# Recurrence over eight contexts: later context loads on GpSimd's queue, and squares, tiles, stores and the preparation placed anew

## The edit

From context 3 on, the raw contexts and their last tiles are loaded by GpSimd's queue instead of SyncE's. The stores of the results and the loads of the next first slots (h_next) go from SyncE's queue to ScalarE's. The squares, the tiles and the norms lie in other places of the rounds, with three new ones (w0, w5, w7). The first slots of batch elements 0 and 1 are read where they are made, in SBUF, and are written to DRAM by one DMA for the later ones. The small vectors and biases are loaded by GpSimd's queue. Buffers of the preparation are placed anew: two thirds of context 1 are loaded early and the last third behind the transposes of the hidden weights, whose raw load comes earlier. Lane 1 starts its first query and its rz part elsewhere.

```diff
-        wqkv_raw = unit[1][:].rearrange("p s d -> p (s d)").bitcast(F32)[:, 0:3 * DC * D].rearrange("p (j c d) -> p j c d", j=3, c=DC)
-        wqkv_s = whhT[:].rearrange("p a c m -> p (a c m)").rearrange("p (j i c d) -> p j i c d", j=3, i=2, c=DC)
+        in_unit1 = unit[1][:].rearrange("p s d -> p (s d)")
+        raw_at = [in_unit1.bitcast(F32)[:, j * DC * D:(j + 1) * DC * D].rearrange("p (c d) -> p c d", c=DC) for j in range(3)]
+        wqkv_raw = [raw_at[1], raw_at[2], raw_at[0]]
+        in_whhT = whhT[:].rearrange("p a c m -> p (a c m)")
+        w_qk = in_whhT[:, 0:16 * D].rearrange("p (j i c d) -> p j i c d", j=2, i=2, c=DC)
+        wqkv_s = [w_qk[:, 0], w_qk[:, 1], in_unit1[:, 18 * D:].rearrange("p (i c d) -> p i c d", i=2, c=DC)]
         wihT = unit[2][:].rearrange("p s d -> p (s d)")[:, 0:2 * DC * G3].rearrange("p (i c g) -> p i c g", i=2, c=DC)
-        wih_raw = words(ctxT[1])[:, 0:GC * D].rearrange("p (g d) -> p g d", g=GC)
+        wih_raw = words(ctxT[0])[:, 0:GC * D].rearrange("p (g d) -> p g d", g=GC)
         whh_halves = ctxT[1][:].rearrange("p c m -> p (c m)").rearrange("p (s d) -> p s d", d=D)
-        f32row = words(ctxT[0])[:, 0:2 * D].rearrange("p (i d) -> p i d", i=2)
+        f32row = in_whhT[:, 16 * D:20 * D].bitcast(F32).rearrange("p (i d) -> p i d", i=2)
         xr = scratch[:].rearrange("p n w -> p (n w)").rearrange("p (t d) -> p t d", t=RT)
-        h0_rows = [h_both[:].rearrange("p n c k -> p (n c k)"),
-                   hs_both[:].rearrange("p n i c k -> p (n i c k)").bitcast(F32)]
+        h0_rows = in_whhT[:, 0:4 * 2 * D].bitcast(F32).rearrange("p (t d) -> p t d", t=RT)
...
+        def first_of(b):
+
+            return h0_rows[:, b // 2].rearrange("p (c n k) -> p n c k", c=DC, n=2)[:, b % 2] if b < 2 else h_next[:]
...
         def squares_in(r, place):
 
             k, m = divmod(r, 3)
-            if m == 1:
-                spans = {"w4": (0, 3), "w2": (3, 8), "w3": (8, MT)}
-                b = 2 * k + 2
-            elif m == 2:
-                spans = {"w3": (0, 6)}
-                b = 2 * k + 3
-            else:
-                spans = {"w1": (6, MT)}
-                b = 2 * k + 1
-            return (b, *spans.get(place, (0, 0))) if b < B else (b, 0, 0)
+            spans = ({"w0": (0, 4), "w4": (4, 8), "w5": (8, 11), "w2": (11, MT)}, {"w5": (0, 3), "w2": (3, 9), "w3": (9, MT)}, {})[m]
+            b = 2 * k + 1 + m
+            return (b, *spans.get(place, (0, 0))) if 1 < b < B else (b, 0, 0)
 
         def tiles_in(r, place):
 
             k, m = divmod(r, 3)
-            if m == 2:
-                spans = {"w1": (0, 4), "w4": (4, 6), "w2": (6, 10), "w3": (10, MT)}
-                b = 2 * k + 2
-            elif m == 0:
-                spans = {"w2": (0, 5), "w3": (5, 8)}
-                b = 2 * k + 1
-            else:
-                spans = {"w1": (8, MT)}
-                b = 2 * k + 1
+            spans = ({"w2": (0, 4), "w3": (4, 8), "w7": (8, 10)}, {"w1": (10, MT)},
+                     {"w1": (0, 4), "w4": (4, 6), "w2": (6, 10), "w3": (10, MT)})[m]
+            b = 2 * k + (1, 1, 2)[m]
             return (b, *spans.get(place, (0, 0))) if 1 < b < B else (b, 0, 0)
 
         def norms_in(r, place):
 
             k, m = divmod(r, 3)
-            b = {(2, "w1"): 2 * k + 2, (0, "w4"): 2 * k + 1}.get((m, place), B)
+            b = {(2, "w1"): 2 * k + 2, (0, "w2"): 2 * k + 1}.get((m, place), B)
             return b if 1 < b < B else None
...
+        def loads(eng, landed, tail_landed):
+
+            def load_context(b, groups=(0, 1, 2), late=None):
+                n_rows = dram.ctx[b]
+                for j in groups:
+                    dst = unit[b % 3][:, 8 * j + 2:8 * j + 10].rearrange("p s d -> p (s d)").bitcast(F32)
+                    eng.dma_start(dst, n_rows[4 * P * j:4 * P * (j + 1), :].rearrange("(p t) d -> p (t d)", t=4))\
+                        .then_inc(late or landed[b % 3], 16)
+
+            def load_tail(b):
+                eng.dma_start(tail[0:TAIL, :], dram.ctx[b][(MT - 1) * P:M, :]).then_inc(tail_landed, 16)
+
+            return load_context, load_tail
...
+            load_context, load_tail = loads(sp, ctx_in, tail_in)
...
-            def load_next(b):
-                sp.wait_ge(h_first[(b - 1) % 2], (b - 1) // 2 + 1)
-                sp.wait_ge(h_lo[(b - 1) % 2], ITERS * ((b - 1) // 2) + 1)
-                sp.dma_start(h_next[:], h0_d[:, b // 2, :, b % 2, :]).then_inc(next_in, 16)
-
-            def store(b):
-                sp.wait_ge(h_new[b % 2], ITERS * (b // 2 + 1))
-                sp.dma_start(res_d[:, b // 2, :, b % 2, :], result(b)).then_inc(stored[b % 2], 16)
...
-            for at, src in ((0, dram.slot_norm_w), (DC, dram.input_norm_w)):
-                sp.dma_start(vec_rows[at:at + DC, :], src.rearrange("(c p) -> c p", p=P)).then_inc(small_in, 16)
...
-            bih, bhh = (b.rearrange("(c p) -> c p", p=P) for b in (dram.gru_bih, dram.gru_bhh))
-            for half in range(2):
-                at = 32 * half
-                for dst, src in ((0, bih[0:2 * DC]), (2 * DC, bhh[0:2 * DC]), (4 * DC, bhh[2 * DC:GC]), (5 * DC, bih[2 * DC:GC])):
-                    sp.dma_start(bias_rows[at + dst:at + dst + src.shape[0], :], src).then_inc(bias_in, 16)
             load_context(0)
             load_tail(0)
             load_wih(1)
             load_wih(2)
-            sp.wait_ge(qkv_split, 3)
-            load_context(1)
-
-            sp.wait_ge(turned, GC)
             sp.dma_start(whh_halves[:, 2:2 * GC + 2].rearrange("p s d -> p (s d)").bitcast(F32).rearrange("p (c d) -> p c d", c=GC),
                          dram.gru_whh.rearrange("(c p) d -> p c d", p=P)).then_inc(whh_in, 16)
+            sp.wait_ge(qkv_split, 3)
+            load_context(1, (0, 1))
+
+            sp.wait_ge(turned, GC)
             turn_context(0)
             sp.wait_ge(tile_low, MT)
             load_tail(1)
-            load_next(1)
-
-            for g, (first, end, highs, lows, folds) in enumerate(((0, 16, 9, 7, DC), (16, 2 * GC, GC, GC, NF))):
-                sp.wait_ge(folded, folds)
+            for g, (first, end, highs, lows) in enumerate(((0, 16, 9, 7), (16, 2 * GC, GC, GC))):
+                if g == 0:
+                    sp.wait_ge(h0_stored, 16)
+                    sp.wait_ge(h_lo[1], 1)
                 sp.wait_ge(whh_hi, highs)
                 sp.wait_ge(whh_lo, lows)
                 sp.dma_start_transpose(whhT[:, first:end].rearrange("p a c m -> p (a c) m"),
                                        whh_halves[:, first:end].rearrange("p s d -> p (s d)")).then_inc(whh_turned[g], 16)
-
+            sp.wait_ge(folded, NF)
+            load_context(1, (2,), late_in)
             load_context(2)
             for g in range(2):
                 sp.wait_ge(whh_turned[g], 16)
             turn_context(1)
             sp.wait_ge(tile_low, 2 * MT)
             load_tail(2)
-            load_next(2)
             for b in range(2, B):
                 turn_context(b)
-                if b + 1 < B:
-                    sp.wait_ge(updated[b % 2], ITERS * (b // 2))
-                    load_context(b + 1)
-                    sp.wait_ge(tile_low, (b + 1) * MT)
-                    load_tail(b + 1)
-                    store(b - 2)
-                    load_next(b + 1)
 
             sp.wait_ge(updated[1], ITERS * (PAIRS - 1))
             sp.dma_start(rows, dram.x.rearrange("b k d -> (b k) d").rearrange("(t p) d -> p t d", p=P)).then_inc(big.x_in, 16)
-            store(B - 3)
             for n in range(2):
...
+            for at, src in ((0, dram.slot_norm_w), (DC, dram.input_norm_w)):
+                pool.dma_start(vec_rows[at:at + DC, :], src.rearrange("(c p) -> c p", p=P)).then_inc(vec_in, 16)
             pool.memset(c.ident32[:], 0.0).then_inc(consts_done, 1)
             pool.memset(c.ones32[:], 1.0).then_inc(consts_done, 1)
+            pool.memset(bias_rows, 0.0).then_inc(zeroed, 1)
             pool.wait_ge(consts_done, 2)
             pool.affine_select(out=c.ident32[:], in_=c.ident32[:], compare_op=ALU.not_equal, fill=1.0,
                                base=0, pattern=[[-1, P]], channel_multiplier=1).then_inc(consts_done, 1)
-            pool.memset(bias_rows, 0.0).then_inc(zeroed, 1)
             pool.memset(tail[:], 0.0).then_inc(zeroed, 1)
+            pool.wait_ge(zeroed, 2)
+            bih, bhh = (b.rearrange("(c p) -> c p", p=P) for b in (dram.gru_bih, dram.gru_bhh))
+            for half in range(2):
+                at = 32 * half
+                for dst, src in ((0, bih[0:2 * DC]), (2 * DC, bhh[0:2 * DC]), (4 * DC, bhh[2 * DC:GC]), (5 * DC, bih[2 * DC:GC])):
+                    pool.dma_start(bias_rows[at + dst:at + dst + src.shape[0], :], src).then_inc(bias_in, 16)
...
+            load_context, load_tail = loads(pool, more_in, more_tail)
+            for b in range(3, B):
+                pool.wait_ge(updated[(b - 1) % 2], ITERS * ((b - 1) // 2))
+                load_context(b)
```

(157 more changed lines are left out.)

## The program it belongs to

```python
def rmsnorm(x, w, eps=EPS):
    return x * jax.lax.rsqrt(jnp.mean(x * x, axis=-1, keepdims=True) + eps) * w
...
# P: the context (8, 1601, 512); slots: layernorm(x) (8, 64, 512); D = 512, NUM_ITERS = 3
Pn = rmsnorm(P, input_norm_w)
k_proj = Pn @ Wk.T
v_proj = Pn @ Wv.T
for _ in range(NUM_ITERS):
    sn = rmsnorm(slots, slot_norm_w)
    q_proj = sn @ Wq.T
    scores = jnp.einsum('bkd,bmd->bkm', q_proj, k_proj) * SCALE
    attn = jax.nn.softmax(scores, axis=-2)
    attn = attn / (jnp.sum(attn, axis=-1, keepdims=True) + EPS)
    updates = jnp.einsum('bkm,bmd->bkd', attn, v_proj)
    slots = gru_cell(updates, slots, gru_wih, gru_whh, gru_bih, gru_bhh)
return slots
...
x = x + _L0_xattn_ref(_layernorm(x, axis=-1), ctx_1024, ...)
x = x + _L0_attn_ref(_layernorm(x, axis=-1), ...)
x = x + _L0_ffn_ref(_layernorm(x, axis=-1), ...)
```

## Where the time went without the edit

| what | value |
|---|---|
| time, median of 3 runs | 1109.31 us (1107.12 to 1110.37) |
| the profiled execution's own time | 1099.15 us |
| its span | 1097.4 us |
| TensorE matmul (PE) busy | 885.4 us, 81% |
| VectorE (DVE) busy | 652.7 us, 59% |
| ScalarE (ACT) busy | 359.8 us, 33% |
| GpSimd (POOL) busy | 4.6 us |
| HBM read over the span | 60.10 MB |
| median landing of one of the 24 context loads of 1024 KB | 8.7 us |

### One profiled run, no edit

One profiled execution on the slowest core, in us unless ns is written; L12 is line 12 of the kernel. 1 busy time (PEld: TensorE's weight loads), 2 busy tenths in 40 slices (PEclk: granted clock), 3 DMA queues, 4 the chain that ended last, 5 costly groups with the idle time before them and its releaser, 6 DMA issues. The chain is left out here.

```text
span 1097.4 us, 38085 instructions
## 1 busy us (share of the span) xinstructions
PE 885.4 (81%) x17686; PEld 714.7 (65%) x17686; DVE 652.7 (59%) x1288; ACT 359.8 (33%) x651; POOL 4.6 (0%) x24
## 2 busy tenths in 40 slices
PE   3587567896988886988886899776597867999998
PEld 1444567886987886988886889776455744344443
DVE  3574537783884783874883876543624856345453
ACT  2552623333333333323333321110235623433321
POOL 0000000000000000000000000000000000000000
PEclk9788888998998998988998999897797987899999
DMA  9563970056173055253074250503123001322201
GB/s 336 220 178 72 221 147 3 4 85 174 22 113 129 3 97 162 33 105 125 5 114 144 47 128 33 117 3 117 40 46 80 21 20 54 101 94 94 99 19 38
DMA packets 159014, 99.97 MB, mean 91 GB/s; under 512 B 129740, under 2 KB 142084, under 8 KB 155788
## 3 DMA queue, kind: packets, MB, share of 16 engines
q1 hardware_dynamic: 157696, 96.42, 34.6%
q10 hardware_dynamic: 1164, 1.19, 0.3%
HBM read 60.10 MB, written 2.88 MB: 57 GB/s over the span
## 5 line engine op out<-in xcount | busy, mean ns | idle before, releaser
L881 PE MATMUL score<-qa,ctxT 128*128 128x64 f16 x3744 | 129.4, 201 | 33.2 <-DVE qa L639 18.2
L881 PEld LDWEIGHTS score<-qa,ctxT 128*128 128x128 f16 x3744 | 126.3, 104 | 35.1 <-DVE qa L639 19.2
L896 PE MATMUL score<-qa,unit 128*128 128x64 f16 (+1 forms) x2496 | 122.6, 197 | 24.5 <-issue 14.8
L896 PEld LDWEIGHTS score<-qa,unit 128*128 128x128 f16 (+1 forms) x2496 | 119.4, 101 | 19.2 <-issue 19.1
L832 PE MATMUL gate<-qa,Bt 128*128 128x64 f16 x3456 | 108.3, 195 | 20.5 <-DVE qa L680 18.2
L832 PEld LDWEIGHTS gate<-hs,whhT 128*128 128x128 f16 x3456 | 111.0, 99 | 18.4 <-issue 12.9
L896 PE MATMUL score<-scratch,unit 128*128 128x64 f16 (+1 forms) x1248 | 120.8, 197 | 2.1 <-issue 2.1
L832 PE MATMUL gate<-hs,whhT 128*128 128x64 f16 x3456 | 113.5, 195 | 10.7 <-issue 10.6
L896 PEld LDWEIGHTS score<-scratch,unit 128*128 128x128 f16 (+1 forms) x1248 | 114.6, 101 | 9.4 <-issue 9.4
L832 PEld LDWEIGHTS gate<-qa,Bt 128*128 128x128 f16 x3456 | 105.5, 99 | 22.0 <-DVE qa L680 19.4
L1624 PE MATMUL e_hid<-e_xs,e_ws 128*128 128x512 f16 x480 | 109.3, 389 | 0.0
(11 more groups left out here) (206 smaller groups left out, 1227.3 us busy)
## 6 DMA issues: line engine op xcount, KB each, us to landing
unit<-in_ctx_dram SPq DMA_DIRECT2D x24, 1024.0 KB, 8.7
ctxT<-in_L_ffn_routed_w_dram SPq DMA_DIRECT2D x24, 512.0 KB, 3.9
ctxT<-in_L_xattn_gru_wih_dram SPq DMA_DIRECT2D x3, 1024.0 KB, 16.9
ctxT<-in_L_xattn_gru_whh_dram SPq DMA_DIRECT2D x1, 3072.0 KB, 11.2
ctxT<-in_L_attn_Wqkv_dram SPq DMA_DIRECT2D x12, 256.0 KB, 8.5
ctxT<-in_L_ffn_shared_w_dram SPq DMA_DIRECT2D x6, 512.0 KB, 6.3
tail<-in_ctx_dram SPq DMA_DIRECT2D x8, 130.0 KB
unit<-in_L_xattn_Wq_dram SPq DMA_DIRECT2D x1, 1024.0 KB, 5.8
```

Source lines behind the costliest of these rows:

```text
L881: mm = pe.matmul(score[n][:, t * K:(t + 1) * K], a, q, start=(k == 0), stop=(k == 3 * DC - 1), skip_group_check=True)
L896: mm = pe.matmul(score[n][:, dc * K:(dc + 1) * K], a, q, start=first, stop=True, skip_group_check=True)
```

## Measured

Faster: a run takes 3.7% less time than it did.

The changed kernel takes 1067.13 us (1063.86 to 1072.44, 4 runs), against 1109.74 us (1107.12 to 1110.37, 4 runs) of the kernel before on the same chip: 42.6 us less, a ratio of 0.9625 with a 95% interval of 0.9574 to 0.9676. The profiled execution took 1063.86 us with a span of 1062.1 us. All of these lie in the recurrence: the last of its exponentials starts at 751.94 us before and at 716.66 after, and what follows takes 345.5 and 345.4 us.

A forecast was written before the change was run, and what follows sets the result against it. The prediction held that TensorE should bound the changed stretch, but ScalarE's in-order waits for raw contexts held it back. From 1109.3 us it took 37 for waits and 3 for the store: 1070 us, range 1052 to 1093.

The forecast's parts named there:

- the five waits: In the rounds, ScalarE's five waits for raw contexts, 74.3 us in all, should vanish nearly whole.
- By which part: In the rounds, GpSimd's queue issuing later contexts early and squares moved into the next round together remove the waits.
- What a wait costs: In the rounds, TensorE loses about 0.5 of ScalarE's 74.3 us of waits, so 37 us are gained.
- The prediction's upper price: At context 3's wait, 405 missing matmuls are worth 12.9 us, 0.70 of 18.35 us; 52 us for all waits.
- The stores: Stores going out directly behind their results, for which VectorE waited 19.4 us, gain perhaps 3 us.
- The preparation: Before the rounds, slots avoiding DRAM and biases off SyncE's queue gain some 5 us; context 1's late third cancels it.
- The sum: Whole kernel: 1109.3 us less 37 for the waits and 3 for the store, about 1070 us.
- The strongest way to the other side: Loads stretch the transposes beside them; TensorE waits about 10 us for each of five loads: about 1119 us; slower 0.08.

## Looking back

### Why the prediction was right in the total, and where its terms were not

**Main cause.** Of the 42.6 us gained, about 26 come from ScalarE no longer standing still for raw contexts. With the loads behind SyncE's transposing DMAs and the squares at the old places, everything else as changed, ScalarE waited 75.1 us in five waits and the kernel took 1092.23 us; from there, moving only the loads to GpSimd's queue brought it to 1064.8 us, moving only the squares to 1066.56 us, and ScalarE waited 0 and 2.7 us in the rounds. The stores on ScalarE's queue give 7.0 us (1099.24 to 1092.23), and the new preparation 8.8 us (1108.05 to 1099.24, by its 95% interval 6.5 to 13.9).

**That the five waits would vanish** was right: 74.3 us before and none after, in the rounds.

**By which part.** The prediction named the queue and the later squares together. Either is enough alone, and the second adds nothing to the first. From SyncE's queue the load of context 3 was issued at 243.4 us, against 219.9 from GpSimd, but the moved squares asked for it only at 258. It matters only that the data lands before ScalarE's in-order program comes to it.

**What a wait costs: this step failed in its size.** The prediction priced the waits at 0.5 of their length, 37 us; they were worth 25.7 to 27.4 us, about 0.35 of 75.1. Between the profiled executions of the kernel with all five waits and of the one with only its loads moved to GpSimd's queue, the price of 0.5 held for the rounds that contain a wait: the first, 17.84 us, made its round 8.93 us longer (60.50 against 51.57 us), and all five came to 38.3 us. What the sum left out is that the other stretches do not stay as they are: they took 10.1 us more once the waits were gone. 6.7 of these lie in the three rounds that follow a long wait. In the first of them VectorE was busy for 40.75 against 38.91 us, with work that it had otherwise done during the wait; that this is what made the round longer is likely but not shown apart. The other 3.4 lie in the last 100 us, where the same 2600 matmuls kept TensorE busy for 87.85 us at a granted clock of 0.94, against 84.92 us at 0.97. For that stretch, which is one execution of each, the runs do not show why the clock was lower.

The prediction's upper price, 0.70 of a wait, took the dense stretch behind a wait, 785 matmuls in 25 us, as what the stretch with it, 380, would hold without it. That was the wrong measure. In the changed kernel the 25 us up to the same point, lane 0's next exponential, hold 646 matmuls (637 with the loads on GpSimd's queue and the squares at their old places), and the 25 us behind it 779. So 266 were missing and not 405, which is 8.5 us at the dense rate, or 0.46 of the 18.35 us that ScalarE waited there, close to the 8.93 us that such a wait cost its round. The cut from 0.70 to 0.5 was a guess that came out right for the rounds with a wait.

**The stores** were priced at 3 us and gave 7.0, so this term was too small. VectorE waited 22.8 us for them with the stores on SyncE's queue, and TensorE's wait for the split of the update was 6.7 us longer. In the profiled executions 4.6 us of the difference lie in the last stretch of the recurrence, where VectorE's wait was only 4.27 us and the granted clock was 0.92 instead of 0.97; how much of the 7.0 us is the wait and how much the clock stays open.

**The preparation** was taken as 5 us won and 5 us lost; it gave 8.8. The loss did not come. ScalarE waited 5.67 us for the late third of context 1, but the transposes of the hidden weights ahead of it were issued at 96.2 us instead of 112.5, so that the context was turned from 128.3 us on, against 130.1 before. On the side of the gain stands what the first slots in SBUF do for lane 1: its first query ran at 133.35 us without a wait, where the kernel before waited 10.00 us and ran it at 148.72. The second exponentials of lane 0 came at 157.49 us instead of 168.15. With the preparation alone changed they came at 157.78, 10.4 us earlier, and the last exponential of the recurrence 6.1 us earlier (745.89 against 751.94), so part of the lead is lost again in the rounds. How these 8.8 us split between the slots, the biases' queue and the earlier raw load was not run apart and stays open.

**The sum** was 1070 us against 1067.13: the waits were overrated by about 10 us, the stores and the preparation underrated by about 13 (4 and 8.8), and these errors cancelled. That the total came within 3 us is luck in this respect.

**The strongest way to the other side**, that loads beside the transposes stretch them and TensorE waits for turned tiles, came only in part. From issue to landing the transposing DMAs took 8.7 us in the median before (7.8 to 9.2) and 10.1 after (8.6 to 16.3), between 200 and 600 us. The loads beside them are the cause: with everything else as changed but the loads on SyncE's queue the median was 8.9 us (7.1 to 9.8), and with the loads on GpSimd's queue and the squares at their old places 9.8 (7.7 to 11.4). It cost nothing that shows in the times (1067.13, 1066.56 and 1064.8 us). TensorE shows no wait for a turned context in the rounds of the changed kernel. The Trainium skill, "DMA: Bandwidth & Descriptors", section "Issuing engines are not separate DMA queues", says that DMAs from different engines run on the same 16 DMA engines and interleave, so that another issuing engine saves only the sequencer's time. The traces agree that they share: the landings of the transposes became longer. That the sequencer's time is "usually small relative to the DMA itself" is not so here: one transposing DMA held SyncE for 5.5 us of its 8.7 (medians). And more than that time was saved. The load of context 3 stood 29.5 us behind the first of the three transposes; 16.0 of these went into issuing them (5.4, 4.8 and 5.8), and the other 13.5 SyncE waited, in program order, for the tiles that ScalarE and VectorE were still making. The prediction, which let the transposes hold SyncE for all of that time, did not part the two.

### What to carry to other kernels

Where an in-order engine stands still for a transfer, look both at what the transfer's queue is doing meanwhile and at what the engine could do first; moving either may be the whole cure, and a second cure adds nothing. Price such a wait by the round with it against the same round without it, and then take something off for the rounds behind it, which were shorter while the waits stood; here 0.5 of the wait became 0.35. Where two stretches are compared for such a price, place both by the same instruction of the program, and do not take a dense stretch as the measure of another: the stretch with the wait gained 266 matmuls, not the 405 that its neighbour promised. A store that guards a buffer belongs into the sum too: here moving the stores gave 7.0 us, where VectorE had waited 22.8.

### What the runs showed of the hardware that was not expected

The issue of a transposing DMA from SBUF is no small thing for its queue: 4.8 to 6.2 us of SyncE for each of the 15 between 200 and 600 us in the kernel before. With the contexts loaded from GpSimd's queue beside them it was 5.4 to 12.1 us in the changed kernel (median 6.4), and 4.9 to 5.7 us (median 5.5) with those loads put back on SyncE's queue. Three plain loads of 1024 KB together held SyncE for 1.5 to 3.7 us over the traces, and GpSimd for 1.6 us.
